# An attention and graph block: output bias on VectorE, a rotated cyclic order, new orders at both ends

### Which function is being tuned?

```python
qkv = (x @ w_qkv).reshape(b, n, 3, H, hd).transpose(2, 0, 3, 1, 4)      # H = 8, hd = 32
attn = where(adj == 0, -inf, einsum('bhnd,bhmd->bhnm', q, k) * scale)
o = einsum('bhnm,bhmd->bhnd', softmax(attn), v).transpose(0, 2, 1, 3).reshape(b, n, d)
o = o @ w_proj + b_proj
x = layernorm(x + o + layernorm(o) * ln_gamma + ln_beta)
out = layernorm(x + einsum('nm,bmd->bnd', adj, x) @ weight + bias)
```

### What does the change do?

The matmul that added the bias is gone from `project`, with the parts, the ones and the chain of VectorE instructions that prepared it; VectorE adds the centred bias to the bank instead (`add_bias`), ahead of the statistics. The bias is loaded as 128 rows in place of 2. The cyclic part runs for t from 5 to 60 (before: to 61) in a new order on all engines. P V now stands at the end of a step, right ahead of the next scores; the transposes, `project` and `aggregate` are one image further behind. In the epilogue the two powers of `tu_power` are instructions of their own. The first product waits for its high and low parts one by one. `probs` and its kind have 4 buffers (3), the small tiles 8 (4).

```diff
-    XR, PR, VR, BR, SR, OR = 4, 3, 8, 8, 4, 4
+    XR, PR, VR, BR, SR, OR = 4, 4, 8, 8, 8, 4
...
+            def add_bias(b):
+                if b == 0:
+                    dve.wait_ge(centered, 3)
+                dve.wait_ge(proj_done, b + 1)
+                nc.vector.tensor_tensor(w_bank[:, 0:D], w_bank[:, 0:D], b_proj_c[:], ALU.add).then_inc(o_made, 1)
+
             def o_statistics(b):
-                dve.wait_ge(proj_done, b + 1)
+                dve.wait_ge(o_made, b + 1)
...
             def project(b):
...
-                nc.tensor.matmul(w_bank[:, 0:D], ones_r[:], bias_parts[:], start=True, stop=False)
...
+            def t_power(b):
+                pool.wait_ge(t_moments, b + 1)
+                nc.gpsimd.tensor_tensor(tu_rstd[:, b % 8, 0], tu_mv[:, b % 8, 0, 1:2], minus_half[:, 0:1],
+                                        ALU.pow).then_inc(tu_rstd_made, 1)
```

More of the change, by code:

```diff
@@ L226, in _ @@
             x_t_low(0)
+            x_t_high(1)
             add_beta(0)
-            x_t_high(1)
-            add_beta(1)
             x_t_low(1)
+            normalise_probs(0, 0)
             x_t_high(2)
             x_t_low(2)
-            normalise_probs(0, 0)
+            add_beta(1)
             normalise_probs(1, 0)
             x_t_high(3)
-            add_beta(2)
-            add_beta(3)
-            add_beta(4)
+            x_t_low(3)
             normalise_probs(0, 1)
             normalise_probs(1, 1)
-            x_t_low(3)
+            add_beta(2)
             normalise_probs(0, 2)
+            x_t_high(4)
+            normalise_probs(1, 2)
             o_power(0)
-            add_beta(5)
-            normalise_probs(1, 2)
+            add_beta(3)
             normalise_probs(0, 3)
-            x_t_high(4)
-            o_power(1)
+            normalise_probs(1, 3)
+            add_beta(4)
             tu_power(0)
[L250 to L256, removed]
+            for t in range(5, B - 3):
+                o_power(t - 4)
+                add_beta(t)
+                normalise_probs(0, t - 1)
                 if t % 2 == 0 and (t + 4) // 2 < PAIRS:
@@ L260, in _ @@
                     x_t_low((t + 3) // 2)
-                bias_x1(t - 4)
+                bias_x1(t - 5)
+                tu_power(t - 4)
                 normalise_probs(1, t - 1)
-                normalise_probs(0, t)
-                tu_power(t - 3)
+            o_power(57)
+            normalise_probs(0, 60)
+            add_beta(61)
+            bias_x1(56)
+            add_beta(62)
+            tu_power(57)
+            o_power(58)
+            bias_x1(57)
+            normalise_probs(1, 60)
+            normalise_probs(0, 61)
+            normalise_probs(1, 61)
+            o_power(59)
+            tu_power(58)
             add_beta(63)
-            o_power(59)
             bias_x1(58)
-            normalise_probs(1, 61)
+            o_power(60)
             normalise_probs(0, 62)
             tu_power(59)
-            o_power(60)
+            normalise_probs(1, 62)
             bias_x1(59)
-            normalise_probs(1, 62)
+            o_power(61)
             normalise_probs(0, 63)
-            tu_power(60)
-            o_power(61)
+            t_power(60)
+            normalise_probs(1, 63)
+            o_power(62)
+            t_power(61)
             bias_x1(60)
-            normalise_probs(1, 63)
-            tu_power(61)
-            o_power(62)
+            u_power(58)
+            t_power(62)
+            o_power(63)
             bias_x1(61)
-            tu_power(62)
-            o_power(63)
             bias_x1(62)
-            tu_power(63)
+            u_power(59)
+            t_power(63)
+            u_power(60)
             bias_x1(63)
-            tu_power(64)
-            tu_power(65)
+            u_power(61)
+            u_power(62)
+            u_power(63)
         @block.scalar
@@ L395, in _ @@
-            gnn_high_part()
-            o_factor(1)
-            evict_probs(0, kq_bank, 3)
-            exps(0, 4)
[L399 to L406, removed]
+            exps(0, 1)
+            evict_values(4)
+            evict_probs(0, kq_bank, 0)
+            evict_probs(1, v_bank, 0)
+            exps(2, 2)
@@ new lines, in _ @@
+            exps(0, 2)
+            evict_k_or_q(4)
+            exps(3, 2)
+            exps(1, 2)
+            evict_probs(0, kq_bank, 1)
+            evict_values(5)
+            o_high_part(0)
+            gnn_high_part()
+            exps(1, 3)
+            evict_probs(1, v_bank, 1)
+            exps(0, 3)
+            evict_k_or_q(5)
+            exps(3, 3)
+            exps(2, 3)
+            o_high_part(1)
+            evict_values(6)
+            evict_probs(0, kq_bank, 2)
+            o_factor(0)
@@ new lines, in _ @@
+            evict_probs(1, v_bank, 2)
+            exps(1, 4)
+            exps(3, 4)
+            exps(2, 4)
+            evict_k_or_q(6)
+            exps(0, 4)
+            for t in range(5, B - 3):
+                o_high_part(t - 3)
+                evict_probs(0, kq_bank, t - 2)
+                o_factor(t - 4)
+                evict_values(t + 2)
+                exps(1, t)
+                y_high_part(t - 5)
+                exps(0, t)
+                evict_probs(1, v_bank, t - 2)
+                evict_k_or_q(t + 2)
+                exps(3, t)
+                exps(2, t)
@@ L422, in _ @@
[L422 to L426, removed]
+            o_high_part(58)
+            o_factor(57)
+            evict_probs(0, kq_bank, 59)
+            evict_values(63)
+            exps(0, 61)
+            y_high_part(56)
+            exps(1, 61)
+            evict_probs(1, v_bank, 59)
+            exps(2, 61)
+            evict_k_or_q(63)
+            exps(3, 61)
+            o_high_part(59)
+            o_factor(58)
@@ L427, in _ @@
+            evict_probs(0, kq_bank, 60)
+            y_high_part(57)
+            evict_probs(1, v_bank, 60)
+            exps(0, 62)
+            o_factor(59)
+            o_high_part(60)
+            evict_probs(0, kq_bank, 61)
             exps(2, 62)
             exps(3, 62)
+            exps(1, 62)
+            normalise_u(55)
+            y_high_part(58)
             evict_probs(1, v_bank, 61)
-            normalise_u(57)
-            evict_probs(0, kq_bank, 62)
+            o_factor(60)
@@ L443, in _ @@
[L443 removed]
             y_high_part(60)
             evict_probs(1, v_bank, 63)
+            o_factor(62)
+            o_high_part(63)
+            normalise_u(57)
+            y_high_part(61)
+            o_factor(63)
+            normalise_u(58)
+            y_high_part(62)
             normalise_u(59)
[L447 to L449 removed]
             normalise_u(60)
[L451 to L452 removed]
+            y_high_part(63)
@@ L600, in _ @@
             mask_and_min(3, 0)
-            mask_and_min(2, 0)
+            center_w_proj(1)
+            invert_sums(1, 0)
             invert_sums(0, 0)
-            proj_low_part()
-            invert_sums(1, 0)
+            mask_and_min(3, 1)
+            mask_and_min(2, 1)
+            mask_and_min(1, 1)
+            center_b_proj()
             mask_and_min(0, 1)
[L606 to L609, removed]
+            center_b_gnn()
@@ L610, in _ @@
             invert_sums(0, 1)
             invert_sums(1, 1)
+            mask_and_min(2, 2)
+            mask_and_min(3, 2)
             mask_and_min(0, 2)
+            proj_low_part()
+            mask_and_min(1, 2)
+            center_w_gnn(0)
+            center_w_gnn(1)
+            invert_sums(0, 2)
+            mask_and_min(1, 3)
+            mask_and_min(0, 3)
             o_low_part(0)
-            mask_and_min(1, 2)
-            mask_and_min(3, 2)
-            mask_and_min(2, 2)
+            mask_and_min(3, 3)
@@ L617, in _ @@
+            invert_sums(1, 2)
+            mask_and_min(2, 3)
+            add_bias(0)
             o_statistics(0)
-            invert_sums(0, 2)
-            center_b_gnn()
             o_aggregate(0)
-            invert_sums(1, 2)
-            mask_and_min(3, 3)
-            mask_and_min(1, 3)
-            mask_and_min(2, 3)
+            invert_sums(0, 3)
+            gnn_low_part()
+            o_low_part(1)
+            invert_sums(1, 3)
+            mask_and_min(1, 4)
+            mask_and_min(3, 4)
@@ L637, in _ @@
-            t_aggregate(0)
-            mask_and_min(0, 4)
-            mask_and_min(1, 4)
-            scale_o(1)
-            normalise_t(0)
-            mask_and_min(2, 4)
-            mask_and_min(3, 4)
-            invert_sums(0, 4)
-            add_x(1)
-            gnn_low_part()
-            t_statistics(1)
-            t_aggregate(1)
-            y_low_part(0)
-            for t in range(5, B - 2):
+            for t in range(5, B - 3):
+                invert_sums(1, t - 1)
+                normalise_t(t - 5)
+                o_low_part(t - 3)
+                mask_and_min(1, t)
+                mask_and_min(0, t)
+                scale_o(t - 4)
+                mask_and_min(3, t)
+                add_x(t - 4)
```

(245 more changed lines are left out.)

239 lines of the change are left out of this document (83 added, 156 removed).

### Where does the old version spend its time?

How to read it: one execution, slowest core, us unless ns; L and a number is a source line. 1 busy time by engine, 2 the same in 40 slices (tenths; PEclk the granted TensorE clock), 3 DMA queues, 4 the chain that set the end, 5 groups by cost and what they waited for, 6 DMA issues and landing times.

```text
span 446.3 us, 14888 instructions
## 1 busy us (share of the span) xinstructions
PE 424.2 (95%) x4824; PEld 388.8 (87%) x4824; DVE 395.1 (89%) x1957; ACT 398.0 (89%) x1542; POOL 361.9 (81%) x458
## 2 busy tenths in 40 slices
PE   8799999999999999999999999999999999998743
PEld 8688899999999999999999999999999999997633
DVE  4789999999999999999999999999999999999872
ACT  4898999999999999999999999999999999999731
POOL 3868888888888888888888888888888888887632
PEclk9999999999999999999999999999999999999995
DMA  8610222211212221121222212212221111000001
GB/s 243 207 48 3 72 61 73 72 50 60 73 49 63 72 73 57 53 73 51 71 62 73 73 45 66 65 57 62 72 73 52 34 50 50 24 15 25 25 26 35
DMA packets 24688, 27.96 MB, mean 63 GB/s; under 512 B 2210, under 2 KB 20516, under 8 KB 24612
## 3 DMA queue, kind: packets, MB, share of 16 engines
q1 hardware_dynamic: 24612, 27.01, 19.8%
HBM read 18.61 MB, written 8.39 MB: 61 GB/s over the span
## 4 chain that ended last, share of the span: by engine, by line
PE 84%; DVE 4%; ACT 4%; POOL 4%; issue 2%; DMA 1%; SPq 1%; POOLq 0%; DVEq 0%; ACTq 0%
PE v_bank L760 21%; PE kq_bank L760 18%; PE w_bank L760 9%; PE s_bank L788 9%; PE oy_bank L806 7%; PE oy_bank L825 6%; PE kq_bank L796 6%; PE v_bank L796 6%; ACT probs L302 2%; PE w_bank L816 2%; POOL probs L178 1%; POOL tu_rstd L201 1%; DMA beta_b<-in_L_gnn_ln_beta 1%; DVE s_bank L530 1%; ACT probs_t L319 1%
## 5 line engine op out<-in xcount | busy, mean ns | idle before, releaser
L302 ACT ACTIVATE probs<-s_bank,neg_max 128x128 f32<-128x128 f32 x512 | 185.9, 388 | 1.2 <-DVE neg_max L530 1.2
L178 POOL TENSOR_TENSOR probs<-probs,row_inv 128x512 f32<-128x512 f32 x128 | 131.8, 1040 | 25.8 <-DVE row_inv L538 22.7
L530 DVE CUSTOM_DVE_ANT_0 s_bank<-s_bank,block_add 128x128 f32<-128x128 f32 x512 | 132.8, 311 | 3.1 <-PE s_bank L788 3.0
L302 ACT ACTIVATION_READ_ACCUMULATOR probs<-s_bank,neg_max 128x1 f32 x512 | 117.2, 229 | 0.0
L530 DVE DVE_READ_ACCUMULATOR2_ANT neg_max<- 128x1 f32 x512 | 71.7, 140 | 0.0
L201 POOL TENSOR_TENSOR tu_rstd<-tu_mv,minus_half 128x2 f32<-128x2 f32 x66 | 46.2, 700 | 25.9 <-DVE tu_mv L589 25.4
L575 DVE TENSOR_SCALAR x<-t_sb,tu_mv,tu_rstd 128x256 f32<-128x256 f32 x64 | 49.7, 776 | 15.6 <-POOL tu_rstd L201 15.6
L208 POOL TENSOR_TENSOR o_rstd<-o_mv,minus_half 128x1 f32<-128x1 f32 x64 | 35.8, 560 | 22.4 <-DVE o_mv L554 22.4
L760 PE MATMUL kq_bank<-xt_hi,wqkv_hi 128*128 128x256 f32 x252 | 51.8, 287 | 1.6 <-POOL xt_lo L190 1.5
L760 PE MATMUL kq_bank<-xt_hi,wqkv_lo 128*128 128x256 f32 x252 | 50.6, 282 | 0.0
L760 PE MATMUL kq_bank<-xt_lo,wqkv_hi 128*128 128x256 f32 x252 | 50.3, 282 | 0.0
(11 more groups left out here) (94 smaller groups left out, 1203.9 us busy)
## 6 DMA issues: line engine op xcount, KB each, us to landing
xt_in<-in_x_cols SPq DMA_DIRECT2D x32, 256.0 KB, 2.7
x_in<-in_x SPq DMA_DIRECT2D x32, 256.0 KB, 2.9
result<-out_sb SPq DMA_DIRECT2D x64, 128.0 KB, 1.7
wqkv<-in_L_gnn_w_qkv SPq DMA_DIRECT2D x3, 256.0 KB, 4.6
wproj<-in_L_gnn_w_proj SPq DMA_DIRECT2D x1, 256.0 KB, 5.1
wgnn<-in_L_gnn_weight SPq DMA_DIRECT2D x1, 256.0 KB, 7.1
beta_b<-in_L_gnn_ln_beta SPq DMA_DIRECT2D x1, 128.0 KB, 4.9
gamma_b<-in_L_gnn_ln_gamma SPq DMA_DIRECT2D x1, 128.0 KB, 5.5
```

Of the source, the lines that this page charges most:

```text
L178: nc.gpsimd.tensor_tensor(p, p, row_inv[:, b % SR, 2 * i:2 * i + 2, :, None].to_broadcast([128, 2, KC, N]), ALU.mult).then_inc(normed[i], 1)
L302: last = nc.scalar.activation(probs[:, b % PR, j, c], s_bank[j][:, c * N:c * N + N], ACT.Exp, bias=neg_max[:, b % SR, j, c:c + 1], scale=- ...
L530: last = nc.vector.tensor_tensor_reduce(out=s, in0=s, in1=block_add[:], scale=-SCALE, scalar=HUGE, op0=ALU.add, op1=ALU.min, accum_out=neg ...
```

### How fast was the old version?

| | |
|---|---|
| time, median of 3 runs | 450.0 us (449.83 to 450.34) |
| profiled execution, own time | 448.11 us |
| its span in the trace | 446.3 us |
| busy share: TensorE matmul, weight load | 95%, 87% |
| busy share: VectorE, ScalarE, GpSimd | 89%, 89%, 81% |
| chain that ended last, by engine | PE 84%; DVE 4%; ACT 4%; POOL 4%; issue 2% |
| matmul `w_bank<-bias_parts,ones_r` | 64 of 285 ns |

### What happened to the run time?

New time over old: 0.9678, so faster.

| | before | after |
|---|---|---|
| time, median | 449.91 us (448.82 to 450.34) | 434.98 us (433.95 to 437.2) |
| ratio | | 0.9678, 95% interval 0.9635 to 0.9722 |
| span of the profiled execution | 446.3 us | 432.5 us |
| PE, PEld busy share | 95%, 87% | 96%, 88% |
| DVE, ACT, POOL busy share | 89%, 89%, 81% | 91%, 91%, 83% |

What follows compares the result with a forecast made beforehand. The prediction took TensorE to bound the cyclic part: 56 steps x 0.12 us = 6.7 us less, with 1 us less at the ends against 1 us of new stalls, giving 443.3 us, range 438.5 to 450.5.

Steps and rivals of the forecast that it cites:

- The price of the matmul: Cyclic part, TensorE: one matmul fewer takes 0.12 us off each step, 6.44 to 6.32 us, 6.7 us over 56 steps.
- That VectorE needs relief to take the addition: Cyclic part: VectorE's 5.95 + 0.465 = 6.42 us exceeds 6.32; `normalise_t` waiting less and running faster brings 6.24 us.
- The strongest way to the other side: Cyclic part: `normalise_t` stays 776 ns, another 0.24 us wait comes; VectorE needs 6.66 us, kernel 462 us; slower overall 0.21.
- The ends: Start and end of the kernel: split powers shorten, the addition lengthens by 0.465 us per chain image; 1 us less together.
- Splitting the powers: Ends of the kernel: split powers shorten the long chains; no size of its own, within the 1 us for both ends.

### Why was the prediction too small?

**The main cause.** The change gained three things, and the prediction had one. Taking the bias matmul out of each step gave 6.7 us of the 13.8 us of span. The stretch behind the last P V became 4.9 us shorter, 4.55 us of it by the new order of the last images. The new beginning, net of the work that it hands on to the end, gave 2.2 us. These two come from parts of the change that act together (below). With only the last images put back in the old order the kernel took 439.2 us where the whole change takes 435.0, and its stretch from the last P V to the end went from 15.95 back to 20.50 us.

**The price of the matmul: right.** The forecast was 0.12 us a step, read as the distance from the start of the bias matmul to the next start, and 56 x 0.12 = 6.7 us. The 55 steps between the scores of image 6 and of image 61 went from 354.64 to 347.97 us. With the matmul put back into the new orders they took 354.19 us; with the bias moved to VectorE in the old orders, 348.22 us. So in the cyclic part the matmul is everything, and the new cyclic order as such next to nothing (0.25 to 0.45 us over the 55 steps).

**That VectorE needs relief to take the addition: the relief came, the need was wrong.** The prediction added 0.465 us to a busy time of 5.95 us a step, found 6.42 against 6.32, and hung the gain on `normalise_t`, which would have to wait less and run faster. It did both: 388 ns for 776, 0.39 us less where the prediction took 0.18, and no wait, so that VectorE was busy 5.96 us of a step and not 6.24. The timeline of the kernel before shows why it took long there:

```profile
201.51 0.73 POOL L223 TENSOR_TENSOR xb<-x_in,beta_b 128x256 f32<-128x256 f32 x1
201.58 0.81 DVE L575 TENSOR_SCALAR x<-t_sb,tu_mv,tu_rstd 128x256 f32<-128x256 f32 x1 [0.24 <-POOL tu_rstd L201]
```

It started 0.07 us behind GpSimd's `add_beta` and ended 0.15 us behind its end (201.58 + 0.81 against 201.51 + 0.73). In the kernel after it starts at 201.35, ahead of `add_beta` at 201.66, and takes 0.38 us. The Trainium skill's page "SBUF — State Buffer", section "Who interferes with whom", says that a `tensor_scalar` of VectorE can run in a mode that shares a pair of ports with GpSimd, and that the one that comes second is held up for the whole of the other's instruction; the trace agrees for `add_beta`, and not for a power on one column of GpSimd, beside which it took its 0.38 us (last section). But the old order would have done as well: with the bias on VectorE and every order as before a step took 6.33 us, VectorE busy 97% of it. In that run VectorE came later to its waits and found them over: the wait for the power went from 2.4 us in 64.4 us to none. It also came 0.21 us behind the start of `add_beta` instead of 0.07, ended again 0.15 us behind its end, and so `normalise_t` took 668 ns and not 807. The strongest way to the other side was 462 us, with `normalise_t` still at 776 ns and a new wait of 0.24 us in each step. A wait of that size did come, 0.25 us per image ahead of the addition, but with VectorE busy 5.96 of 6.33 us it was slack.

**The ends: the step that failed.** The prediction put 1 us less for start and end together, less 1 us for stalls, nothing in sum. The two ends together gained 7.1 us. The prediction took the end for a chain of fixed length that the addition lengthens, and did not ask what on that chain belonged to other images. The chain of work that ended last in the kernel before shows it, columns start us, us, what (short pieces of the chain are left out):

```profile
432.42 0.44 DVE w_bank L558
432.92 0.31 issue
433.23 0.41 DVE u_sb L581
433.64 0.34 DVE t_raw L567
433.98 0.33 DVE u_raw L585
434.68 0.71 POOL tu_rstd L201
435.42 0.42 DVE x L575
435.97 1.20 PE oy_bank L825 x4
437.17 1.29 PE v_bank L760 x6
438.49 0.44 DVE u_sb L581
438.94 0.44 DVE u_raw L585
```

Between the scaling of image 63 and its `normalise_t` (DVE x) stand the addition and the statistics of image 61 (`u_sb`, `u_raw`), and behind it the second layer of 62 and its statistics, all ahead of the low part (`y_t_lo`) that the last product needs. Timeline of ScalarE's high part of image 63 and of that low part, which VectorE took 1.94 us after the high part was done:

```profile
437.20 0.38 ACT L329 ACTIVATE y_t_hi<-oy_bank 128x256 fp32r<-128x256 f32 x1 [1.28 <-PE oy_bank L825]
...
439.52 0.38 DVE L471 TENSOR_TENSOR y_t_lo<-oy_bank,y_t_hi 128x256 fp32r<-128x256 f32 x1
```

In the kernel after, the chain from the same scaling to the last second-layer product; `normalise_t` of image 63 (423.87) ran beside it, and TensorE took the second layer of 62 ahead of the adjacency product of 63:

```profile
421.64 0.42 DVE w_bank L580
422.09 0.43 DVE t_sb L585
422.55 0.43 DVE t_raw L589
422.98 0.07 DVE tu_mv L611
423.05 0.08 issue
423.12 0.39 DVE u_sb L603
423.51 0.34 DVE y_t_lo L497
423.85 0.14 issue
423.99 0.95 PE v_bank L813 x6
424.94 0.46 PE oy_bank L881 x4
425.42 0.39 ACT y_t_hi L344
425.83 0.43 DVE y_t_lo L497
426.27 0.14 issue
426.40 1.64 PE v_bank L813 x6
```

From the start of the last `project` (the bias matmul left out) to the start of the last second-layer product it takes 8.17 us (418.23 to 426.40), before 11.63 us (428.42 to 440.05); and that `project` starts 1.68 us behind the start of its P V where it was 2.98. The largest part lies between `normalise_t` of image 63 and the last product, 2.53 us (423.87 to 426.40) where it was 4.63 (435.42 to 440.05): the low part now follows the high part at once (425.42 and 425.83). Work of images 61 and 62 still stands on this chain, but less of it. Part of the gain is the clock. In the kernel before TensorE waited 3.31 us ahead of the last adjacency product, and that product and the second layer behind it ran at a granted clock of 0.50, 1.2 GHz, and took from 435.97 to the next step at 438.49, 2.52 us; in the kernel after the same two ran at full clock and took 1.43 us (423.99 to 425.42), and the clock fell only for the very last product. That is 1.1 us of the 4.9, an estimate from these rows, as no run changed the clock alone. The Trainium skill's page "TensorE: Matmul & The Clock Gate", section "What's actually happening", says that the clock has a half and a full level, set by how busy TensorE has lately been; the trace agrees, with 0.50 in the one window and 1.00 in the other. Splitting the powers, the one thing that the prediction named as a gain of the tail, gave 0.3 us of it when done alone.

The new order of the last images is not worth as much in every setting. With the old beginning and cyclic order it gave 3.5 us with the bias as a matmul (20.86 to 17.38) and 1.5 us with the bias on VectorE (20.99 to 19.52). There `project` of image 63 (the bias matmul left out) started 2.8 us behind its P V, as the bank was not free before VectorE had added x to image 62, and in the second of these kernels TensorE ran at a granted clock of 0.50 from 431.3 us on, in the second layer of 62, the adjacency product of 63 and the last product. With the bias as a matmul in the new orders the stretch was 15.21 us.

**The beginning.** It gained 3.77 us up to the scores of image 6, of which 1.55 came back ahead of the last P V as work handed on: up to there TensorE has 22 matmuls fewer (4 with the bias, 6 of `project`, 4 of the adjacency product, 8 transposes), and 18 of them it does later. The gain lies between the scores of image 1 and of image 6, 31.24 us before and 27.50 after. With the bias on VectorE in the old beginning this stretch took 32.01 and, in a second such kernel, 31.95 us; in the new beginning with the old order of the last images, 27.49. So taking the matmul out gained nothing there without the new order. Nor did the new order with the matmul put back: the scores of image 6 came at 48.12 us (46.89 before, 43.12 after), as the preparation of the bias then held VectorE up.

**What stays open:** how much of the 2.2 us is the order and how much the bias matmuls of the eight images there, 8 x 0.12 = 0.96 us at most, an estimate from the price in the steps; and how the first 16 us depend on the larger load, as kernels with the same beginning reached the scores of image 1 at 15.92 and at 17.54 us.

### What carries over to other kernels?

Where one engine has no gap, take an instruction off it and price it by the distance between starts; here a helper could take it although it came to be 97% busy, because its waits for others shrank as it fell behind. Then read the beginning and the end by themselves, image by image: ask of each instruction on the last image's chain whose work it is, and move what belongs to older images behind it. Look there too at the gaps of the matmul engine: here the clock fell to 0.50 in one of 3.31 us, and the next products on the same chain paid for it. Measure such parts together too, since here the new order of the last images gave between 1.5 and 4.6 us, depending on what ran ahead of it.

### What did the hardware show beside that?

An instruction of VectorE can be held up by GpSimd for half of its time without any wait in the profile: `normalise_t` counted as busy for 807 ns and needed 383. Near the end of the kernel before, with no `add_beta` beside it (414.03), it took 0.41 us in the same order. Beside the power on one column (201.16 to 201.77), which runs on GpSimd as well, it took its 0.38 us in the kernel after, so not every GpSimd instruction held it up.
